# Residual sums behind the bank sums, and a later down scaling for five tiles, in the coded stage of a two-layer token kernel

**Trace summary.** One profiled execution on the slowest core, in us unless ns is written; L12 is line 12 of the kernel. 1 busy time (PEld: TensorE's weight loads), 2 busy tenths in 40 slices (PEclk: granted clock), 3 DMA queues, 4 the chain that ended last, 5 costly groups with the idle time before them and its releaser, 6 DMA issues.

```text
span 1355.5 us, 22338 instructions
## 1 busy us (share of the span) xinstructions
PE 1305.0 (96%) x7987; PEld 1089.7 (80%) x7987; DVE 894.8 (66%) x1645; ACT 809.8 (60%) x1645; POOL 391.8 (29%) x324
## 2 busy tenths in 40 slices
PE   6899999999999888999999999999999999999997
PEld 5788888888888666788788787787888888888886
DVE  5889888898888978666766877776532232223446
ACT  4899898998989987656656666632211121213324
POOL 3122111221112116566766766510210120120000
PEclk8999999999999999999999999999999999999999
DMA  4110000000000113001201300100010010000001
GB/s 161 48 48 1 1 0 0 0 0 0 0 0 0 50 47 109 1 1 47 78 1 48 125 8 1 42 22 24 25 46 0 10 62 0 24 0 1 32 32 62
DMA packets 15511, 39.23 MB, mean 29 GB/s; under 512 B 2256, under 2 KB 2640, under 8 KB 14928
## 3 DMA queue, kind: packets, MB, share of 16 engines
q1 hardware_dynamic: 15440, 38.30, 8.4%
HBM read 34.10 MB, written 4.19 MB: 28 GB/s over the span
## 4 chain that ended last, share of the span: by engine, by line
PE 82%; DVE 10%; ACT 4%; issue 2%; POOL 1%; DMA 0%; DVEq 0%; ACTq 0%; POOLq 0%
PE PB L63 18%; PE PB L65 17%; PE PB L64 17%; PE PB L1579 6%; PE PB L1581 6%; PE PB L641 5%; PE PB L599 2%; PE PB L627 2%; PE PB L658 2%; DVE X L1233 1%; DVE tT L1216 1%; PE PB L1448 1%; PE PB L1537 1%; DVE taKTT L494 1%; PE PB L621 1%
## 5 line engine op out<-in xcount | busy, mean ns | idle before, releaser
L1216 DVE SCALAR_TENSOR_TENSOR tT<-PB,tsgu,tT 128x512 f32<-128x512 f32 x224 | 157.8, 745 | 98.6 <-PE PB L1581 93.6
L1025 ACT ACTIVATE tT<-PB,tsgu 128x512 f32<-128x512 f32 x224 | 142.0, 686 | 113.5 <-PE PB L1581 107.3
L936 POOL TENSOR_TENSOR tT<-tT 128x512 f32<-128x512 f32 x112 | 170.6, 1523 | 128.8 <-DVE tT L1216 128.8
L397 ACT ACTIVATE taPR<-PB,anmx 128x128 f32<-128x128 f32 (+1 forms) x512 | 181.2, 431 | 25.1 <-DVE anmx L502 23.6
L1579 PE MATMUL PB<-tXTH,tQ 128*128 128x512 f32 x448 | 177.6, 396 | 12.0 <-DVE tT L1216 7.3
L1581 PE MATMUL PB<-tXTL,tQ 128*128 128x512 f32 x448 | 175.6, 392 | 0.0
L1412 DVE TENSOR_TENSOR tHF<-PB,tSG 128x512 f32<-128x512 f32 x40 | 27.7, 692 | 180.8 <-PE PB L65 180.8
L502 DVE TENSOR_REDUCE anmx<-PB 128x2 f32<-128x512 f32 (+1 forms) x192 | 128.8, 682 | 11.0 <-PE PB L621 9.9
L320 POOL TENSOR_TENSOR taRA<-taRA,taRB 128x512 f32<-128x512 f32 x31 | 39.9, 1287 | 318.6 <-DVE taRB L477 318.6
L63 PE MATMUL PB<-tXTH,tGUH 128*128 128x512 f32 x320 | 125.2, 391 | 0.0
L65 PE MATMUL PB<-tXTH,tGUL 128*128 128x512 f32 x320 | 124.6, 389 | 0.0
(11 more groups left out here) (184 smaller groups left out, 3202.0 us busy)
## 6 DMA issues: line engine op xcount, KB each, us to landing
tRGI<-in_gu SPq DMA_DIRECT2D x14, 512.0 KB, 4.2
tRG<-in_gu SPq DMA_DIRECT2D x10, 512.0 KB, 3.6
X<-in_x SPq DMA_DIRECT2D x8, 512.0 KB, 3.6
X<-in_wqkvo SPq DMA_DIRECT2D x4, 1024.0 KB, 6.7
tRDI<-in_d SPq DMA_DIRECT2D x14, 256.0 KB, 2.7
tSC<-in_sd SPq DMA_DIRECT2D x14, 256.0 KB, 4.1
out<-X SPq DMA_DIRECT2D x7, 512.0 KB, 2.8
tRD<-in_d SPq DMA_DIRECT2D x10, 256.0 KB, 3.3
```

Of the source, the lines that this page charges most:

```text
L397: ins = nc.scalar.activation(PR[:, j, h * w:(h + 1) * w], SC[j][:, h * w:(h + 1) * w], ACT.Exp, bias=nmx[:, j, h:h + 1])
L936: nc.gpsimd.tensor_tensor(t[:, 0, :], t[:, 0, :], t[:, 1, :], ALU.add).then_inc(self.s_sum, 1)
L1025: nc.scalar.activation(self.T[:, m % 4, p, :], PB[k][:, :], ACT.Identity, scale=self.sgu[:, c:c + 1]).then_inc(self.s_ta, 1)
L1216: nc.vector.scalar_tensor_tensor(t, PB[k][:, :], self.sgu[:, c:c + 1], t, ALU.mult, ALU.add).then_inc(self.s_tv, 1)
```

**Old kernel.**

- median of 3 runs: 1358.52 us (1358.29 to 1359.02)
- the profiled execution, its time: 1357.33 us
- its span: 1355.5 us
- mean granted TensorE clock: 0.994
- PE (TensorE matmul) busy: 1305.0 us, 96%
- DVE (VectorE) busy: 894.8 us, 66%
- ACT (ScalarE) busy: 809.8 us, 60%
- POOL (GpSimd) busy: 391.8 us, 29%
- chain that ended last: PE 82%, DVE 10%, ACT 4%, issue 2%, POOL 1%
- bank sums of `leave` on DVE, L1216: x224, 157.8 us, 745 ns each

**Task.**

```python
x = x + attention(layernorm(x), wq, wk, wv, wo)                 # 32 heads, rotary, causal
h = silu(layernorm(x) @ Wg.T) * (layernorm(x) @ Wu.T)           # Wg, Wu: 1792 x 512, W[o, i] = q[o, i] * s[o, i // 128]
x = x + h @ Wd.T                                                # Wd: 512 x 1792, codes and scales
x = x + polynomial_attention_and_ffn(layernorm(x))              # six fused powers, and a gated network of 1248
x = x + top2_of_8_low_rank_experts(layernorm(x))
```

**Modification.**

`DOWN_AT` gives for each tile the units at which its down weights are scaled, rounded, and their remainder taken. By default these are the units they were: first, first + 1, first + 1. For tiles 7 and 11 the remainder comes one unit later; for tiles 8, 12 and 13 all three steps come one unit later. And the sums of banks 2 and 3 stand behind the unit's first `leave` where they stood ahead of it, in every visit of the coded stage.

```diff
+DOWN_AT = {i: (n, n + 1, n + 1) for i, n in FIRST0.items()}
+DOWN_AT.update({7: (22, 23, 24), 8: (24, 25, 25), 11: (38, 39, 40), 12: (40, 41, 41), 13: (41, 42, 42)})
...
     # ScalarE, unit n
-                if FIRST0[i] + 1 == n:
+                if DOWN_AT[i][1] == n:
                     down_high(i)
...
     # VectorE, unit n
+            if n >= 2:
+                leave(n, 0)
             if n >= 4 and VISIT[n - 4][3]:
                 add(n - 4, (2, 3))
-            if n >= 2:
-                leave(n, 0)
             if n >= 1:
                 times_up(n - 1)
...
             for i in range(F0 // P):
-                if FIRST0[i] == n and i > 0:
+                if DOWN_AT[i][0] == n and i > 0:
                     down_scale(i)
-                if FIRST0[i] + 1 == n:
+                if DOWN_AT[i][2] == n:
                     down_low(i)
```

**Effect.** Run time stayed within half a per cent, down by 0.4%.

The kernel with the change took 1352.67 us (median of 5 runs, 1351.2 to 1353.12) beside 1358.52 us before (5 runs, 1357.36 to 1359.02): ratio 0.996, 95% interval 0.9947 to 0.9973.

What follows compares the result with a forecast made beforehand. TensorE was taken to set the coded stage's pace, with nothing removed from it. Gains of 1.1, 1.1 and 1.0 us at three visit ends made 3.2, taken as 3.0: 1355.5 us, range 1354.2 to 1357.6.

Steps and rivals of the forecast that it cites:

- three places: Visit ends in the second and third groups' first visits and the last: residual sums behind bank sums win 1.1, 1.1, 1.0 us.
- the time that TensorE loses ahead of its down matmuls: First placed visit end: down matmuls start at 657.40 instead of 655.83, losing 1.57 us; about 0.4 us stays, 1.1 is won.
- four listed waits: TensorE's bank-filling matmuls from 560 us on: four waits for VectorE's bank sums, 4.5 us, all a better order can win.
- the predicted 3.2: Sum in us of the gains at the three visit ends, before the cut to 3.0.
- new collisions: TensorE, now earlier, may meet VectorE again and lose some gain: 3.2 us was taken as 3.0.
- insurance and no gain: Moved down scaling leaves the late unit; its results still come about 1.4 us before TensorE's need, so no gain was counted.
- The feared other side: All eleven visit ends: down matmuls wait 0.4 us each for later residual sums; with gains halved, about 1361 us.

**Why the prediction was wrong.**

The coded stage runs through units 0 to 55, each with a gate half and an up half in which TensorE fills four banks. After each visit, one group's run of units over a block of tokens, VectorE also adds sums onto the residual. The main cause of the gain is the order of these residual sums: with them behind the unit's first bank sums, TensorE gets its banks back sooner at five visit ends, units 8, 23, 39, 49 and 54, and gains 0.81, 1.07, 1.04, 0.82 and 1.19 us there, 4.93 us over the stage. With that order alone, and the down scaling where it was, the same five gains stood; with the down scaling moved alone, no unit moved by over 0.02 us and the ratio was 1.0.

The direction and the mechanism were right. The prediction named three places: the visit ends that fall into the first visits of the second and third group (units 23 and 39), and the last one (unit 54). It worked out 1.1, 1.1 and 1.0 us for them; they gave 1.07, 1.04 and 1.19. At the first the time that TensorE loses ahead of its down matmuls was to fall from 1.57 to 0.4 us, with about 0.15 of the 0.4 us put down to the down matmul that now waits for a residual sum. The size was right and that share was not: about 0.5 us stayed in the unit (the next one started at 657.52, and 14 matmuls at 0.227 us behind the up half's start would have been 657.01), but 0.4 us of it lies ahead of the down matmuls, in small pauses for banks 2 and 3 and in the 0.34 us that passed from the first matmul behind each pause to the next. The down matmul itself started 0.25 us behind the matmul ahead of it, at nearly the usual pace.

What failed is the step that four listed waits for VectorE's bank sums, 4.5 us, are "all that a better order on VectorE can win there", of which three were placed and summed: the list of places was too short.

- The waits were counted from 560 us on, while the coded stage begins at 486 us. The first visit end at which TensorE lost time, unit 8, stood at 558 us, just outside the window.
- Inside the window there were four waits and three were placed. The fourth, 0.54 us at 824.99 us, was unit 49, a visit end too, and was left out of the sum.

With the change in place but the old order in these two units alone, 0.82 and 0.83 us were lost again, and 3.25 us of gain was left: the predicted 3.2. So 1.6 us of the miss is these two places, and with them alone the time would lie below the predicted range. Another 0.2 us had been taken off for new collisions, which did not come. The other 0.9 us of the 5.85 us stands outside the five places. The two profiled executions, 1357.33 and 1353.12 us, do not show it: they differ by 4.21 us. It is within the interval of the ratio, and 21 later runs of the kernel before had a median of 1357.75 us instead of 1358.52; whether any of it is a gain stays open.

Why these two units wait at all was missed as well. They have no down scaling beside them, and other visit ends with the same VectorE work lose nothing. In them the gate half fills bank 0 last and the up half takes bank 0 first, so TensorE needs VectorE's second bank sum at the start of the half and not 1.4 us into it. Unit 54, the last of the predicted places, is of this kind too, with a further operation of 1.27 us on VectorE ahead of it: there 0.54 us of its 1.73 us wait is left. In the kernel before, with only the up halves of the two units taking bank 1 ahead of bank 0, the loss at the start of unit 8's up half fell from 0.71 to about 0.24 us.

The later down scaling, of five tiles' down weights, was called insurance and no gain. Beside the old order that holds. Beside the new one it pays: with the order alone, units 24 and 40, right behind two of the places, lost 0.39 and 0.36 us, since a scaling that lasts 1.77 us came directly ahead of the next bank sums. Of the 4.93 us, 0.7 us stands only because both parts were made together: 4.23 us was gained with the order alone.

The feared other side, down matmuls that wait for the later residual sums at all eleven visit ends, did not come: no such wait is listed, and from unit 5 on no unit of the changed kernel is longer by over 0.03 us than before.

**What to carry to other kernels.**

When one engine serves two kinds of consumers, put first what the pacing engine takes next, and what it takes a half unit later behind it; then go through every repeat of the pattern, over the whole stage, by comparing the start of each unit with the next, instead of adding up listed waits from a window. A bracketed wait of a pipelined engine is short by the modelled overlap (0.55 shown where 0.71 was lost), and pauses below it are not listed at all. Where the order of the buffers changes between two steps, the buffer filled last may be wanted first: slack that holds everywhere else is gone there.

**What the runs showed of the hardware.**

The same down scaling, 128x512, took 0.68 or 1.77 us, by what GpSimd did. In the kernel with the residual sums put later and the down scaling left where it was, GpSimd's sum ran from 657.43 to 659.10 and VectorE's scaling, begun at 657.87, ended at 659.64, 0.54 us behind it. All long scalings of the six traces (1.77 to 1.79 us) read like this: each began while a GpSimd operation was under way, and ended 0.54 or 0.55 us behind it. In the kernel before it was the other way round at the same place: VectorE's remainder and scaling ran 0.68 us each, back to back, and GpSimd's sum, which has taken 1.29 us elsewhere, took 2.27 us:

```profile
658.61 0.68 DVE L1243 TENSOR_TENSOR tDL<-tSC,tDH 128x512 fp32r<-128x512 f32 x1
659.21 0.68 DVE L1238 TENSOR_TENSOR tSC<-tRDI,tSC 128x512 f32<-128x512 int32 x1
```

```profile
650.71 1.29 POOL L936 TENSOR_TENSOR tT<-tT 128x512 f32<-128x512 f32 x1 [1.06 <-DVE tT L1216]
...
658.77 2.27 POOL L936 TENSOR_TENSOR tT<-tT 128x512 f32<-128x512 f32 x1 [0.25 <-DVE tT L1216]
661.00 1.29 POOL L940 TENSOR_TENSOR tHL<-tT,tHH 128x512 fp32r<-128x512 f32 x1
```

The bank sums and the residual sums, which read one input from PSUM, showed no such spread: 1.40 to 1.41 us for a pair of bank sums and 1.27 to 1.28 us for a pair of residual sums in all these stretches. The Trainium skill, SBUF — State Buffer, section "Who interferes with whom", says that a VectorE instruction with two SBUF inputs contends with a GpSimd instruction that reads SBUF. The Trainium skill also says there that contention is an exclusive lock on the ports that the two share. These rows agree, for a scaling and a remainder that read two tiles each: the instruction that was held ended 0.54 us (VectorE, which takes 0.68 us elsewhere) or 1.15 us (GpSimd, 1.29 us elsewhere) behind the other, nearly its whole usual length. So the trace shows the block as a longer instruction, not as idle time. Which of the two pays cannot be read from the recorded starts: in both kernels the scaling began 0.44 us behind GpSimd's sum, and it took 0.68 us in one and 1.77 us in the other. What decides it stays open.
